# Routed weights split into hi and lo in two halves each, one half per up block

## The edit

Each part's split becomes two instructions of 128x1024 in place of one of 128x2048 on each engine, so a part's `whi_done` and `wlo_done` count to two. Parts 0, 1 and 2, which were split whole at blocks 2, 4 and 6 (ScalarE) and after blocks 2, 4 and 7 (VectorE), are now split one half per block in blocks 2 to 7, on ScalarE between `silu` and `h_hi`. Part 3 is split in halves with the work on the next piece's tokens between them. D0 and D1 keep their place. Of the first expert's last piece the order stays, with twice the instructions. TensorE's program changes only in the counts that it waits for.

```diff
--- before.py
+++ after.py
@@ -1414,24 +1414,30 @@
                     sp.wait_ge(*freed["split"])
                     sp.wait_ge(*freed["state"])
                 elif q >= RING:
-                    sp.wait_ge(wlo_done[q - RING], 2)
-                sp.wait_ge(whi_done[q], 1)
+                    sp.wait_ge(wlo_done[q - RING], 4)
+                sp.wait_ge(whi_done[q], 2)
                 load_part(sp, q, 1)
             with sp.Fori(2, E) as e:
                 for q in range(PARTS):
                     if q < RING:
-                        sp.wait_ge(wlo_done[q + RING], e)
+                        sp.wait_ge(wlo_done[q + RING], 2 * e)
                     else:
-                        sp.wait_ge(wlo_done[q - RING], e + 1)
+                        sp.wait_ge(wlo_done[q - RING], 2 * e + 2)
                     load_part(sp, q, e)
 
-        def split_hi(act, q, e):
-            act.wait_ge(raw_loaded[q], (e + 1) * 32)
-            act.activation(whi[q][:], raw_of(q, e), ACT.Copy).then_inc(whi_done[q], 1)
-
-        def split_lo(dve, q, e):
-            dve.wait_ge(whi_done[q], e + 1)
-            dve.tensor_tensor(wlo[q][:], raw_of(q, e), whi[q][:], ALU.subtract).then_inc(wlo_done[q], 1)
+        HALVES = (slice(0, 2), slice(2, 4))
+
+        def split_hi(act, q, e, halves=(0, 1)):
+            for n in halves:
+                if n == 0:
+                    act.wait_ge(raw_loaded[q], (e + 1) * 32)
+                act.activation(whi[q][:, HALVES[n]], raw_of(q, e)[:, HALVES[n]], ACT.Copy).then_inc(whi_done[q], 1)
+
+        def split_lo(dve, q, e, halves=(0, 1)):
+            for n in halves:
+                dve.wait_ge(whi_done[q], 2 * e + n + 1)
+                dve.tensor_tensor(wlo[q][:, HALVES[n]], raw_of(q, e)[:, HALVES[n]], whi[q][:, HALVES[n]], ALU.subtract)\
+                    .then_inc(wlo_done[q], 1)
 
         @block.gpsimd
         def _(pool):
@@ -1575,30 +1581,32 @@
                             act.wait_ge(y_mm[g], p + 1)
                     act.activation(hT[:, 0, b], h[b % 2][:], ACT.Copy).then_inc(hhi, 1)
 
-                def hi(q):
+                def hi(q, halves=(0, 1)):
                     if split:
-                        if q < D0:
+                        if halves[0] == 1:
+                            pass
+                        elif q < D0:
                             act.wait_ge(u_mm, p * NI + 2 * q + 2)
                         elif q == D0:
                             act.wait_ge(d0_mm, p * 2 + 4)
                         else:
                             for g in range(GROUPS):
                                 act.wait_ge(y_mm[g], p + 2)
-                        split_hi(act, q, e + 1)
+                        split_hi(act, q, e + 1, halves)
 
                 first = full is not None
                 for b in range(NI):
                     silu(b)
-                    if b == NI - 2:
-                        hi(0 if first else 2)
+                    if first and b == NI - 2:
+                        hi(0)
+                    if not first and b >= 2:
+                        hi(b // 2 - 1, (b % 2,))
                     if b == NI - 1:
                         act.wait_ge(u_mm, p * NI + NI)
                         x_hi(p + 1, 0)
                     h_hi(b)
                     if first and b in (0, 2, 4):
                         own_part(act, own, OWN[b // 2], full)
-                    elif b in (2, 4):
-                        hi(b // 2 - 1)
                 if first:
                     hi(1)
                     x_hi(p + 1, 1)
@@ -1606,9 +1614,10 @@
                     x_hi(p + 1, 2)
                     hi(NQ - 1)
                 else:
-                    hi(NQ - 1)
-                    for g in range(1, GROUPS):
-                        x_hi(p + 1, g)
+                    hi(NQ - 1, (0,))
+                    x_hi(p + 1, 1)
+                    hi(NQ - 1, (1,))
+                    x_hi(p + 1, 2)
                 hi(D0)
 
                 def gated(g):
@@ -1667,9 +1676,9 @@
                     dve.wait_ge(hhi, p * NI + b + 1)
                     dve.tensor_tensor(hT[:, 1, b], h[b % 2][:], hT[:, 0, b], ALU.subtract).then_inc(hlo, 1)
 
-                def lo(q):
+                def lo(q, halves=(0, 1)):
                     if split:
-                        split_lo(dve, q, e + 1)
+                        split_lo(dve, q, e + 1, halves)
 
                 def total(g):
                     dve.wait_ge(y_mm[g], p + 2)
@@ -1691,15 +1700,20 @@
                     h_lo(b)
                     if first and b in (0, 2, 4):
                         own_part(dve, own, OWN[b // 2], full)
-                    elif b in (2, 4):
-                        lo(b // 2 - 1)
-                lo(0 if first else 2)
-                x_lo(p + 1, 1)
-                lo(1 if first else NQ - 1)
-                x_lo(p + 1, 2)
+                    if not first and b >= 2:
+                        lo(b // 2 - 1, (b % 2,))
                 if first:
+                    lo(0)
+                    x_lo(p + 1, 1)
+                    lo(1)
+                    x_lo(p + 1, 2)
                     lo(2)
                     lo(NQ - 1)
+                else:
+                    lo(NQ - 1, (0,))
+                    x_lo(p + 1, 1)
+                    lo(NQ - 1, (1,))
+                    x_lo(p + 1, 2)
                 lo(D0)
 
                 def absent():
@@ -1763,7 +1777,7 @@
 
                 for b in range(NI):
                     if b % 2 == 0:
-                        pe.wait_ge(wlo_done[b // 2], e + 1)
+                        pe.wait_ge(wlo_done[b // 2], 2 * e + 2)
                     pe.wait_ge(sg_done, p * NI + b + 1)
                     up(b, 0, psG, g_mm)
                     pe.wait_ge(h_done, p * NI + b + 1)
@@ -1787,7 +1801,7 @@
                     n = pe.value_load(listed[0:1, 1, bass.ds(p, 1)], min_val=LEAST, max_val=MOST_UNITS)
                     pe.wait_ge(xlo, (p + 1) * GROUPS)
                     by_size(pe, n, lambda size: up_part(p, e, size))
-                    pe.wait_ge(wlo_done[D0], e + 1)
+                    pe.wait_ge(wlo_done[D0], 2 * e + 2)
                     pe.wait_ge(hlo, p * NI + KH)
                     pe.wait_ge(z_done[0], p + 1)
                     down(0, 0)
@@ -1798,7 +1812,7 @@
                     third(pe, n, lambda: down(0, 2).then_inc(d0_mm, 1), lambda: pe.sem_inc(d0_mm, 1))
                     ahead = pe.value_load(listed[0:1, 1, bass.ds(p + 1, 1)], min_val=LEAST, max_val=MOST_UNITS)
                     third(pe, ahead, lambda: turn_x(p + 1, 2), lambda: passed_x(p + 1, 2))
-                    pe.wait_ge(wlo_done[D1], e + 1)
+                    pe.wait_ge(wlo_done[D1], 2 * e + 2)
                     pe.wait_ge(hlo, p * NI + NI)
                     for g in range(2):
                         down(1, g).then_inc(y_mm[g], 1)
```

## The computation

```python
def _swiglu(x, gw, uw, dw):
    return jax.nn.silu(x @ gw) * (x @ uw) @ dw

x  = hidden_states.reshape(-1, h)              # 8192 tokens x 512
shared_out = _swiglu(x, shared_gate_w, shared_up_w, shared_down_w)
logits = x @ gate_w                            # 32 experts, top 1
xs = x * sigmoid(max(logits))
# tokens sorted by expert; expert weights 512x1024, 512x1024, 1024x512
g = grouped_mm(sorted_x, routed_gate_w); u = grouped_mm(sorted_x, routed_up_w)
d = grouped_mm(silu(g) * u, routed_down_w)
...
s = recurrence(layernorm(x))                   # a linear recurrence in the log domain, two projections
out = x + s * silu(shared_out + d[inv])
```

## Baseline

| | us |
|---|---|
| median of 3 runs | 3920.63 |
| lowest, highest | 3920.53, 3926.07 |
| the profiled execution | 3918.78 |
| its span in the trace | 3917.1 |
| TensorE busy | 3826.1 (98% of the span) |
| VectorE busy | 2113.8 (54%) |
| ScalarE busy | 1976.1 (50%) |
| GpSimd busy | 782.7 (20%) |

### Profiler output for the unedited kernel

The page is one execution under the profiler, slowest core; times in us unless marked ns, Lnnn a source line. Parts: engine busy times, 40 slices in busy tenths (PEclk is TensorE's granted clock), DMA queues, the critical chain, the costliest instruction groups (busy, mean ns, idle before and its releaser), DMA issues.

```text
span 3917.1 us, 57366 instructions
## 1 busy us (share of the span) xinstructions
PE 3826.1 (98%) x19358; PEld 3269.6 (83%) x19359; DVE 2113.8 (54%) x3098; ACT 1976.1 (50%) x2668; POOL 782.7 (20%) x840
## 2 busy tenths in 40 slices
PE   8999999999989999999999999989999999999998
PEld 6888888888867788888888888878999998999997
DVE  5333323333346655555555555566666767677674
ACT  3222222222237667677676767754445545455453
POOL 2010110101015100000000000033334334344433
PEclk9999999999989999999999999999999999999999
DMA  5222222222121100000010000076667768677673
GB/s 174 86 92 98 91 91 93 95 84 96 66 75 56 52 33 32 32 32 32 34 63 32 32 32 32 22 255 223 219 218 247 249 220 275 229 266 246 227 260 124
DMA packets 309384, 481.10 MB, mean 123 GB/s; under 512 B 32571, under 2 KB 208828, under 8 KB 305477
## 3 DMA queue, kind: packets, MB, share of 16 engines
q1 hardware_dynamic: 271700, 361.19, 27.4%
q0 software_dynamic: 37616, 119.08, 8.7%
HBM read 364.73 MB, written 102.99 MB: 119 GB/s over the span
## 4 chain that ended last, share of the span: by engine, by line
PE 53%; issue 6%; ACT 5%; DVE 5%; DVEq 1%; DMA 1%; ACTq 0%; POOL 0%; SPq 0%; POOLq 0%
PE bank L87 12%; PE bank L89 12%; PE bank L88 12%; PE bank L1779 9%; PE bank L1169 5%; PE bank L1173 3%; ACT whi L1430 2%; DVE th L1664 2%; PE bank L1729 1%; DVEq L1312 1%; ACT thT L1576 1%; DVE yo L1682 1%; DVE hs L1049 1%; ACT L1016 0%; DMA harmless<-in_L_attn_x,at_x 0%
## 5 line engine op out<-in xcount | busy, mean ns | idle before, releaser
L87 PE MATMUL bank<-txT,whi 128*128 128x256 f32 (+2 forms) x2048 | 615.1, 300 | 12.9 <-DVE th L1664 6.2
L89 PE MATMUL bank<-txT,wlo 128*128 128x256 f32 (+2 forms) x2048 | 609.3, 298 | 0.0
L88 PE MATMUL bank<-txT,whi 128*128 128x256 f32 (+2 forms) x2048 | 609.3, 297 | 0.0
L87 PE MATMUL bank<-xT,w_hi 128*128 128x512 f32 x1536 | 598.4, 390 | 1.6 <-DVE b2all L1074 1.6
L88 PE MATMUL bank<-xT,w_hi 128*128 128x512 f32 x1536 | 598.2, 389 | 0.0
L89 PE MATMUL bank<-xT,w_lo 128*128 128x512 f32 x1536 | 598.2, 389 | 0.0
L1434 DVE TENSOR_TENSOR wlo<-raw,whi 128x2048 fp32r<-128x2048 f32 x186 | 425.9, 2290 | 114.9 <-ACT whi L1430 114.9
L1779 PE MATMUL bank<-whi,thT 128*128 128x512 f32 x1264 | 413.4, 397 | 6.8 <-issue 4.6
L606 DVE TENSOR_TENSOR h_act<-h_act,psU 128x512 f32<-128x512 f32 x128 | 88.1, 688 | 604.8 <-PE psU L89 603.6
L87 PEld LDWEIGHTS bank<-txT,whi 128*128 128x128 f32 x2048 | 390.4, 191 | 19.9 <-DVE th L1664 12.0
L88 PEld LDWEIGHTS bank<-txT,whi 128*128 128x128 f32 x2048 | 390.7, 191 | 1.2
(11 more groups left out here) (211 smaller groups left out, 7672.9 us busy)
## 6 DMA issues: line engine op xcount, KB each, us to landing
raw<-in_L_ffn_routed_gate_w SPq DMA_DIRECT2D x124, 512.0 KB, 3.7
raw<-in_L_ffn_routed_up_w SPq DMA_DIRECT2D x124, 512.0 KB, 5.2
raw<-in_L_ffn_routed_down_w SPq DMA_DIRECT2D x124, 512.0 KB, 5.0
xT_dram<-xT SPq DMA_DIRECT2D x16, 2048.0 KB, 6.3
xT<-xT_dram SPq DMA_DIRECT2D x14, 2048.0 KB, 8.2
xs_dram<-x_in SPq DMA_DIRECT2D x16, 1024.0 KB, 4.4
ss_dram<-y_sb SPq DMA_DIRECT2D x64, 256.0 KB, 2.0
ss_dram<-ry SPq DMA_DIRECT2D x64, 256.0 KB, 2.2
```

Source lines behind the costliest of these rows:

```text
L87: pe.matmul(out, w[0], x[0], start=start, stop=False)
L88: pe.matmul(out, w[0], x[1], start=False, stop=False)
L89: return pe.matmul(out, w[1], x[0], start=False, stop=stop)
```

## Timing with the edit

About level: a run takes 0.46% less time than it did.

The changed kernel takes 3904.27 us (median; 3902.95 to 3906.16) against 3921.6 us for the kernel before (3920.53 to 3926.07), measured side by side. The ratio is 0.9954, 95% interval 0.9940 to 0.9969: about 17 us faster, beyond the low end of my range (3908) and clear of noise.

What follows compares the result with a forecast made beforehand. TensorE was taken as the bound; 3 to 4 us gained on th against 2 to 3 us lost on the next tokens was put near -2 us, giving 3918.5 us, range 3908 to 3926.

Steps and rivals of the forecast that it cites:

- What bounds the sweep: Routed sweep: TensorE is the bound, no matmul goes, and all its waits on the other two engines are worth 15 to 20 us.
- What it adds: 192 splits: a second instruction each adds some 29 us to VectorE and a like amount to ScalarE, by itself costing nothing.
- two banks already hide a delay of 2.3 us there: Up blocks: halves leave the product th less delayed, but two banks already cover 2.3 us of delay, so no gain priced.
- the waits for the product at the start of a piece: Waits for th, placed behind D1: halves gain near 0.25 us in perhaps half of 32 pieces, 3 to 4 us.
- the waits for the next tokens: Behind two half splits, 2.4 us against 2.3: stay or grow by 0.15 us each, 24 times, +2 to 3 us where exposed.
- The halves of D1: Start of a piece: VectorE starts at once instead of waiting 0.39 us for ScalarE's whole copy, gaining 3 to 4 us.
- The sum: Whole kernel: the gain on th and the loss on the next tokens together come to near -2 us.
- The rival on the slower side: Added fixed costs land ahead of the next tokens' split in most pieces, lengthening both waits, to 3930 us; slower had 0.09.

## Review

### Why the prediction missed

**What bounds the sweep: right, but its price was too low.** I forecast that TensorE is the bound, that no matmul goes, and that all its waits on the other two engines together are worth 15 to 20 us. Measured: 17.3 us less (3921.6 to 3904.3), while the named waits of the weight loads for the product th and for the next tokens fell only from 27.2 to 9.8 us. More was there: in the changed kernel the short pieces (matmuls of 256 columns) in which no weight load waits take 34.8 us at the shortest, or 35.3 where the next piece has a third group of tokens. Fifteen of that length would take some 526 us, an estimate, 24 less than the 550.2 of the kernel before.

**What it adds: right in size.** I took 0.15 us for a second VectorE instruction, some 29 us for 192 of them, and as much for ScalarE. Two of 1219 ns against one of 2290 ns give 0.15 us, and ScalarE's two of 1050 against 1903 give 0.20. The busy time grew by 13.2 us on VectorE and 28.1 us on ScalarE; it is less than the sum of the durations because an instruction's record begins before the one ahead of it ends (a lo that ends at 3029.89, the product behind it from 3029.81). Both engines have room for it: in the changed kernel's fullest stretch of 400 us VectorE is busy for 286.9 us and ScalarE for 221.8. (I had called both idle for a third or more; for VectorE it was 30 to 32% before.)

**The step that failed: "two banks already hide a delay of 2.3 us there".** With that I put at nothing what a better place of the splits in the up blocks could gain. I looked at one delay, the whole lo on VectorE, and found the slack larger. But the delays add along a chain that passes between both engines. In a short piece a block is 2.9 us of TensorE. ScalarE did silu of block 4, idled 0.87 us for the product, did h_hi, and then the 1.90 us copy; only then could VectorE start its 2.29 us lo, and only behind that lo the product of block 5, 21.8 us into the piece. The up matmuls of block 7, which need the bank that this product empties, waited 0.4 to 0.5 us. Everything behind stayed late, so the transposes of the next tokens waited 0.5 us more. I had put the waits for the product at the start of a piece. Of 22 such waits from 2700 us on only 7 stand there; 15, one for each short piece, stand at block 7. And I had the waits for the next tokens follow the lo of parts 2 and 3, where the longer one, ahead of the first transposes after the up blocks, follows the product of block 7 in all fifteen short pieces.

**The main cause.** The gain comes from the place of ScalarE's copies, which alone gives 13.7 of the 17.3 us; the halves are not needed for it. With the two copies of parts 0 and 1 moved ahead of h_hi, whole, and nothing else of the change, the kernel took 3907.9 us against 3921.6 (ratio 0.9962, interval 0.9948 to 0.9976), and its fifteen short pieces 536.8 us, against 536.6 with the whole change and 550.2 before. With only part 1's copy moved they took 542.0. With every split halved and none moved they took 549.8, and the kernel 3916.2. In the new place the copy runs in time in which ScalarE waited for VectorE's product: with the two copies moved alone that idle time fell from 305.9 to 262.6 us. Not tried was VectorE's lo alone, spread over the blocks with the copies in their old place. The thirteen long pieces (320 or 384 columns) took 603.8 us before and 603.7 after; there the slack of two banks really is enough, and piece by piece all the waits of the steady stretch are in the short ones.

**Why the rest of the change adds so little.** That the whole change and the two moved copies come to the same sum is partly chance. Nine of the fifteen short pieces are shorter with the whole change than with the two copies moved, 3.9 us together: the waits for the next tokens, 9.2 us there from 2700 to 3850 us, are all but gone from them. The other six are longer, 3.7 us together: five have a late start of silu, told below, and one has its up product of block 2 held up by 1.0 us, behind a wait of 2.7 us of ScalarE for the weights of D0 in the piece before it. The changed kernel has nine such waits, 12.4 us together, the kernel before and that with the two copies moved none. Why these weights land later for the spread halves was not followed up.

**What the halves do by themselves.** Halved in their old places they made the kernel 5 us faster (3916.2 against 3921.6). They do let VectorE start 0.85 us earlier, which takes away the wait at block 7 in short pieces that follow a short one. It was given back: in the kernels with halved splits silu of block 6 or 7 starts up to 2.7 us later than ScalarE and the modelled end of the gate matmul would allow, in part of the pieces. In the changed kernel too: this is ScalarE in a short piece that follows a long one (it starts at 3213.3), with VectorE's product behind it:

```profile
3237.98 0.49 ACT L1573 ACTIVATE tsg<-bank 128x384 f32<-128x384 f32 x1 [1.82 <-remote]
...
3238.50 0.55 DVE L1673 TENSOR_TENSOR th<-tsg,bank 128x384 f32<-128x384 f32 x1 [0.61 <-ACT tsg L1573]
```

The five pieces with such a start of 1.8 us take 36.5 to 36.6 us; the ten other short ones take 34.8 to 36.4, eight of them under 35.5. With halved splits and three of the nine gathers per piece left out, no silu behind block 0 starts late, and the short pieces took 531.9 us and the kernel 3896.7. That these starts need the gathers is shown, in one trace of each kernel; whether by their issue or by their transfers, and why the kernels with whole splits and the same gathers have none, is open.

**The halves of D1** (the second half of the down weights). I forecast 3 to 4 us of gain because VectorE could start on the first half of D1 at once. The lo does end 0.4 us earlier, but the next product does not start earlier: VectorE's sequencer is still reading three registers for the next expert, 2.9 us in all. The stall at block 2 in short pieces that follow a long one is 0.25 us before and 0.36 to 0.60 after. With D1 alone whole again the kernel took 3904.2 us against 3904.3, so neither my gain nor the cost is there in the sum.

**The waits for the next tokens.** I had them stay or grow, for 2 to 3 us of loss, because they follow two half splits in place of one whole one. They fell from 15.2 to 4.7 us. The new order around part 3 (the last part of gate and up) is not what did it: with that order put back the kernel took 3905.8 us (interval of its ratio 0.9941 to 0.9975, which holds that of the change, 0.9954).

**The sum.** My own terms, 3 to 4 us of gain and 2 to 3 of loss, make about -1 us and not the -2 that I wrote; against 17 us measured it changes nothing.

**The rival on the slower side**, that the fixed costs land ahead of the next tokens' split and lengthen both waits, to 3930 us, did not happen: both waits shrank, for th from 12.0 to 5.1 us and for the next tokens from 15.2 to 4.7.

**What stays open.** The profiles of the changed kernel and of the one with two whole copies moved agree in the steady stretch within 0.2 us, and their medians differ by 3.6 us; in the profiles that difference lies ahead of 2700 us, and was not followed up.

### What to carry to other kernels

When an in-order engine does side work between two steps of a hand-over, put it where the engine would wait for its partner and not behind that wait: here two 1.9 us copies moved by one position were worth 14 us (3921.6 to 3907.9), and cutting every split in two without moving it 5 us. Expect the next limit behind it: here late starts of silu and late weights took back what the rest of the change gained. Judge the slack of a double buffer by the sum of the delays around the whole loop of both engines, at the smallest piece, where the period is shortest; and find each wait by its place in a piece before pricing it.

### What the runs showed of the hardware that was not expected

An increment by TensorE can be recorded late. In one short piece of the kernel with halved splits in their old places, the increments of the up matmul of block 6, of the transposes and of the gate matmul of block 7 are recorded 1.7, 2.8 and 2.9 us behind the modelled ends of their matmuls. The product of block 6 and silu of block 7, which wait for the first and the last of them, start only then. As the ends are modelled, the trace does not say whether the increment or the matmul itself is late. TensorE also stops inside a group of matmuls in that trace, up to 1.1 us. With three gathers fewer neither happens from the fourth piece to the last but one. The Trainium skill, page "DMA: Bandwidth & Descriptors", section "Why a DMA increments its semaphore by 16 and not by 1", says that each DMA engine that takes part in a transfer posts its own +1 to the semaphore, all sixteen for one that GpSimd issues in software. The kernel waits for 16 on each gather. That these increments hold up TensorE's is a conjecture which no run here tests.

The reading of registers from memory on VectorE at the head of an expert, three loads and their branches, takes about 2.9 us. In the kernel before it starts at 3222.07, with the whole lo ahead of it at 3222.06. In the changed kernel, at the same place, it starts at 3217.31: behind the start of the first half, at 3216.74, and right behind the end of ScalarE's second half copy, at 3217.27, for which the second half of the lo waits. That the reading starts when the last instruction ahead of it may go is my reading of these two places.
